# LayerNorm statistics emitted ahead of the modulation product, four wmod buffers, and K before V

## The edit

The statistics of x tiles 0 to 13, and the normalised tiles 0 to 11, are put on the lists ahead of the modulation product, in three quarter buffers instead of one (two of them in the place that `k_fm` and `v_tm` take later). The first two `wk` blocks are loaded there too. `wmodb` has four buffers. After `modall` come quarters 0 and 1 of the transposes, then tiles 12 to 15, then quarters 2 and 3. The `wv` load and the `wo` cast now stand behind the memsets, which wait for the last transpose. K is projected before V.

```diff
+    xhq2 = sb("xhq2", [128, 4, D], BF16, off=O_KV + 16384)
+    xhq3 = sb("xhq3", [128, 4, D], BF16, off=O_KV)
-    wmodb = sb("wmodb", [128, 2, 3072], BF16, off=O_A)
+    wmodb = sb("wmodb", [128, 4, 3072], BF16, off=O_A)
...
+    XHB = [xhq, xhq2, xhq3, xhq2]
...
+    for tc in range(14):
+        emit_xload(tc)
+        emit_stats(tc)
+        if tc < 12:
+            emit_xhat(tc)
+
+    wk_ld = {}
+    for kh in (0, 1):
+        ev("gp", lambda e, kh=kh: e.dma_start(
+            wblk[:, kh, :, :],
...
     for g in range(4):
         for kc in range(NCD):
-            par = kc % 2
+            par = kc % 4
             idx = g * NCD + kc
-            wfree = [(c_pe, chunk_done[idx - 2])] if idx >= 2 else []
+            wfree = [(c_pe, chunk_done[idx - 4])] if idx >= 4 else []
...
+    emit_trq(0)
+    emit_trq(1)
+    TRQ1 = ln_tr_done[2]
+    emit_xhat(12, extra=[(c_tr, TRQ1)])
+    emit_xhat(13, extra=[(c_tr, TRQ1)])
+    emit_xload(14)
+    emit_stats(14)
+    emit_xhat(14, extra=[(c_tr, TRQ1)])
+    emit_xload(15)
+    emit_stats(15)
+    emit_xhat(15, extra=[(c_tr, TRQ1)])
+    emit_trq(2)
+    emit_trq(3)
...
+    ev("gp", lambda e: e.memset(k_fm[:, :, 0:512], 0.0), inc=c_gp,
+       waits=[(c_tr, LN1_TR)])
+    ev("gp", lambda e: e.memset(v_tm[:, 0:4, :], 0.0), inc=c_gp)
+    PADS = c_gp.n
+
+    ev("gp", lambda e: e.dma_start(
+        wv_rs[:, :, :], wv.rearrange("(c p) n -> p c n", p=128)),
+       sc=dWv, waits=[(c_tr, ln_tr_done[1])])
     ev("gp", lambda e: e.dma_start(wo16, wo), sc=dCn)
...
+    for kh in range(HK):
+        par = kh % 2
+        if kh < 2:
+            ld = wk_ld[kh]
+        else:
+            ev("gp", lambda e, kh=kh, par=par: e.dma_start(
+                wblk[:, par, :, :],
...
+               sc=dWb[par], waits=[(c_pe, kh_done[kh - 2])])
...
     for tc in range(NTC):
...
-                    w0 = [(dCn, WV_OK), (c_ev, H1_EV)] + bw(bk)
+                    w0 = [(dWv, WV_OK)] + bw(bk)
```

More of the change, by code:

```diff
@@ L164, in build @@
     dCn = C("dCn", 16)
-    dWm = [C("dWm0", 16), C("dWm1", 16)]
+    dWm = [C("dWm0", 16), C("dWm1", 16), C("dWm2", 16), C("dWm3", 16)]
     dWb = [C("dWb0", 16), C("dWb1", 16)]
@@ L179, in build @@
     dOL = [C("dO0", 16), C("dO1", 16), C("dO2", 16), C("dO3", 16)]
+    dWv = C("dWv", 16)
     c_pe = C("c_pe")
@@ L292, in build, with emit_xload, emit_stats @@
     VEC_EV = c_ev.n
+    XHB = [xhq, xhq2, xhq3, xhq2]
+    ln_tr_done = [0] * 9
+    xld = {}
+    xh_done = {}
+    def emit_xload(tc):
+        par = tc % 2
+        rel = [(c_sq, tc - 1), (c_vxh, tc - 1)]
+        ev("sy", lambda e, tc=tc, par=par: e.dma_start(
+            s_x1[:, par, :], xin[tc * 128:(tc + 1) * 128, :]),
+           sc=dX[par], waits=rel)
+        xld[tc] = (dX[par], dX[par].n)
+    def emit_stats(tc):
+        par = tc % 2
+        nx = xld[tc]
+        ev("ve", lambda e, tc=tc, par=par: e.reduce_sum(
+            sumx[:, tc:tc + 1], s_x1[:, par, :], AX.X),
+           waits=[nx], sc=c_ve)
+        ev("se", lambda e, tc=tc, par=par: e.activation(
+            sq1[:, :], s_x1[:, par, :], AF.Square, bias=0.0, scale=1.0,
+            accum_out=ssq[:, tc:tc + 1]),
+           sc=c_sq, waits=[nx])
+        ev("ve", lambda e, tc=tc: e.tensor_scalar(
+            smean[:, tc:tc + 1], sumx[:, tc:tc + 1], INV_D, None, ALU.mult),
+           waits=[(c_sq, tc + 1)], sc=c_ve)
+        ev("ve", lambda e, tc=tc: e.tensor_scalar(
+            svar[:, tc:tc + 1], ssq[:, tc:tc + 1], INV_D, EPS, ALU.mult,
+            ALU.add), sc=c_ve)
+        ev("ve", lambda e, tc=tc: e.tensor_tensor(
+            tmpa[:, tc:tc + 1], smean[:, tc:tc + 1], smean[:, tc:tc + 1],
+            ALU.mult), sc=c_ve)
+        ev("ve", lambda e, tc=tc: e.tensor_tensor(
+            svar[:, tc:tc + 1], svar[:, tc:tc + 1], tmpa[:, tc:tc + 1],
+            ALU.subtract), sc=c_ve, inc=c_vst)
+        ev("se", lambda e, tc=tc: e.sqrt(ssd[:, tc:tc + 1], svar[:, tc:tc + 1]),
+           inc=c_ssd, waits=[(c_vst, c_vst.n)])
+        ev("ve", lambda e, tc=tc: e.reciprocal(srstd[:, tc:tc + 1],
+                                               ssd[:, tc:tc + 1]),
+           inc=c_vr, waits=[(c_ssd, c_ssd.n)])
@@ new lines, in emit_xhat @@
+    def emit_xhat(tc, extra=()):
+        par = tc % 2
+        q4 = tc % 4
+        qq = tc // 4
+        buf = XHB[qq]
+        ev("ve", lambda e, tc=tc, par=par, q4=q4, buf=buf: e.tensor_scalar(
+            buf[:, q4, :], s_x1[:, par, :], smean[:, tc:tc + 1],
+            srstd[:, tc:tc + 1], ALU.subtract, ALU.mult),
+           inc=c_vxh, waits=[(c_vr, c_vr.n)] + list(extra))
+        if q4 == 3:
+            xh_done[qq] = c_vxh.n
+    for tc in range(14):
[3 more added lines that the diff above has]
+            emit_xhat(tc)
@@ L294, in build @@
+    wk_ld = {}
+    for kh in (0, 1):
+        ev("gp", lambda e, kh=kh: e.dma_start(
+            wblk[:, kh, :, :],
+            wk[:, kh * 128:(kh + 1) * 128].rearrange("(c p) n -> p c n",
+                                                     p=128)),
+           sc=dWb[kh])
+        wk_ld[kh] = dWb[kh].n
     chunk_done = {}
@@ L361, in build @@
     MASKS_OK = dCn.n
[L363 to L427, removed]
@@ new lines, in emit_trq @@
+    def emit_trq(qq):
+        buf = XHB[qq]
+        for dc in range(NCD):
+            bk = dc % 2
+            for t4 in range(4):
+                w0 = []
+                if t4 == 0:
+                    w0 = [(c_vxh, xh_done[qq]), (dCn, ID_OK)] + bw(6 + bk)
+                ev("pe", lambda e, t4=t4, dc=dc, bk=bk, buf=buf: e.matmul(
+                    bankf(6 + bk)[:, t4 * 128:(t4 + 1) * 128],
+                    buf[:, t4, dc * 128:(dc + 1) * 128], id_bf[:, :],
+                    start=(t4 == 0), stop=(t4 == 3)),
+                   inc=(c_tr if t4 == 3 else None), waits=w0)
+            ev("se", lambda e, dc=dc, bk=bk, qq=qq: e.activation(
+                h1[:, dc, qq * 512:(qq + 1) * 512], bankf(6 + bk),
+                AF.Identity, bias=modall[:, dc:dc + 1],
+                scale=modall[:, 16 + dc:17 + dc]),
+               inc=c_ev, waits=[(c_tr, c_tr.n), (c_mod, 1)])
+            brel(6 + bk, c_ev)
+        ln_tr_done[qq + 1] = c_tr.n
@@ L428, in build @@
+    emit_trq(0)
[11 more added lines that the diff above has]
+    emit_trq(3)
     H1_EV = c_ev.n
     LN1_TR = c_tr.n
-    ev("gp", lambda e: e.memset(k_fm[:, :, 0:512], 0.0), inc=c_gp)
+    ev("gp", lambda e: e.memset(k_fm[:, :, 0:512], 0.0), inc=c_gp,
+       waits=[(c_tr, LN1_TR)])
@@ L437, in build @@
         wv_rs[:, :, :], wv.rearrange("(c p) n -> p c n", p=128)),
-       sc=dCn, waits=[(c_tr, LN1_TR)])
-    WV_OK = dCn.n
+       sc=dWv, waits=[(c_tr, ln_tr_done[1])])
+    WV_OK = dWv.n
+    ev("gp", lambda e: e.dma_start(wo16, wo), sc=dCn)
+    WO16_OK = dCn.n
     pj = 0
+    kh_done = {}
+    for kh in range(HK):
[5 more added lines that the diff above has]
+                wblk[:, par, :, :],
+                wk[:, kh * 128:(kh + 1) * 128].rearrange("(c p) n -> p c n",
+                                                         p=128)),
+               sc=dWb[par], waits=[(c_pe, kh_done[kh - 2])])
+            ld = dWb[par].n
+        for tt in range(4):
+            bk = 2 + pj % 4
+            for kc in range(NCD):
+                w0 = []
+                if kc == 0:
+                    w0 = [(dWb[par], ld), (c_ev, H1_EV)] + bw(bk)
+                ev("pe", lambda e, par=par, tt=tt, kc=kc, bk=bk: e.matmul(
+                    bankf(bk), wblk[:, par, kc, :],
+                    h1[:, kc, tt * 512:(tt + 1) * 512],
+                    start=(kc == 0), stop=(kc == NCD - 1)),
+                   inc=(c_pe if kc == NCD - 1 else None), waits=w0)
+            ev("ve", lambda e, kh=kh, tt=tt, bk=bk: e.tensor_copy(
+                k_fm[:, kh, 512 + tt * 512:512 + (tt + 1) * 512], bankf(bk)),
+               inc=c_ve, waits=[(c_pe, c_pe.n), (c_gp, PADS)])
+            brel(bk, c_ve)
+            pj += 1
+        kh_done[kh] = c_pe.n
     for tc in range(NTC):
@@ L456, in build @@
         pj += 1
[L457 to L482, removed]
+    VK_EV = c_ve.n
     h_done = {}
@@ L486, in build @@
         par = h % 2
-        wfree = [(c_pe, h_done[h - 2])] if h >= 2 else [(c_pe, kh_done[2 + par])]
+        wfree = [(c_pe, h_done[h - 2])] if h >= 2 else [
+            (c_pe, kh_done[2 + par])]
         ev("gp", lambda e, h=h, par=par: e.dma_start(
@@ L511, in build @@
         qev_done[h] = c_ev.n
-    VK_EV = c_ve.n
     Q_EV = c_ev.n
```

## The computation

```python
mod = (_silu(c) @ wmod).reshape(8, 6, 1, -1)        # wmod: 2048 x 12288, f32
sa, ca, ga, sb, cb, gb = (mod[:, i] for i in range(6))
h = _layernorm(x, axis=-1) * (1 + ca) + sa
x = x + ga * attention(h, Wq, Wk, Wv, Wo)           # 16 heads, 4 KV heads, window 512
h = _layernorm(x, axis=-1) * (1 + cb) + sb
x = x + gb * ffn(h)                                 # 2048 -> 6144 -> 2048
```

## Where the time went without the edit

| what | value |
|---|---|
| measured time, median of 2 runs | 4124.22 us |
| profiled execution, its own time | 4119.1 us |
| its span, slowest core | 4117.6 us |
| TensorE matmul busy | 3271.9 us (79%) |
| `wmod` loads | 64, 7.7 us each from issue to landing (median) |
| share of the 16 DMA engines busy, 100 to 300 us | 0.73 |
| x loads of the first LayerNorm | 16, 4.7 / 4.8 / 70.9 us to landing (min / median / max) |
| busy in 410 to 660 us: `h1` evictions on ScalarE | 46.4 us |
| busy there: x row sums and `xhq` on VectorE | 36.5 and 21.5 us |
| the four `wk` loads | 6.2 / 12.7 / 20.4 us to landing, the first two issued right behind `wv` |
| Q projection, TensorE | 771.1 to 992.2 us, idle 0.4 us |

### One profiled run, no edit

One profiled execution on the slowest core, in us unless ns is written; L12 is line 12 of the kernel. 1 busy time (PEld: TensorE's weight loads), 2 busy tenths in 40 slices (PEclk: granted clock), 3 DMA queues, 4 the chain that ended last, 5 costly groups with the idle time before them and its releaser, 6 DMA issues.

```text
span 4117.6 us, 48784 instructions; the slowest of 8 cores (4101.9 to 4117.6 us)
## 1 busy us (share of the span) xinstructions
PE 3271.9 (79%) x16778; PEld 1537.8 (37%) x16778; DVE 805.3 (20%) x1682; ACT 773.2 (19%) x1329; POOL 477.1 (12%) x664
## 2 busy tenths in 40 slices
PE   3444026998666666996999969999969999699999
PEld 0100013444334343443444434444434444344444
DVE  0000141101555555002111130111131101311111
ACT  0000051013555555122110011110021100211100
POOL 1000000002444444200000100000000001000000
PEclk7555557999888888997999989999979999799999
DMA  6777832339999999712222431223322223222232
GB/s 122 131 126 133 120 107 39 36 37 80 106 105 107 105 107 109 91 37 72 75 75 85 128 110 62 77 77 108 128 72 77 75 87 128 95 72 77 77 115 101
DMA packets 475306, 377.76 MB, mean 92 GB/s; under 512 B 384928, under 2 KB 387680, under 8 KB 470720
## 3 DMA queue, kind: packets, MB, share of 16 engines
q0 software_dynamic: 372928, 181.67, 37.3%
q1 hardware_dynamic: 102144, 192.97, 14.4%
HBM read 505.40 MB, written 62.96 MB: 138 GB/s over the span
## 4 chain that ended last, share of the span: by engine, by line
PE 74%; DMA 8%; issue 7%; DVE 6%; ACT 3%; another core or an unknown queue 2%; DVEq 0%; ACTq 0%; POOL 0%; POOLq 0%; SPq 0%
PE PSf L819 16%; PE PSf L881 16%; PE PSf L829 16%; DMA wmodb<-wmod 7%; PE PSf L499 5%; PE PSf L652 5%; PE PSf L552 2%; PE PSf L535 2%; PE PSf L311 2%; PE PSf L566 2%; PE PSf L448 1%; PE PSf L472 1%; PE PSf L539 1%; ACT s_p L600 1%
## 5 line engine op out<-in xcount | busy, mean ns | idle before, releaser
L819 PE MATMUL PSf<-h,g 128*128 128x512 bf16 x3072 | 704.2, 383 | 4.5 <-ACT h L791 4.5
L829 PE MATMUL PSf<-h,u8w 128*128 128x512 bf16 x3072 | 694.4, 379 | 0.0
L881 PE MATMUL PSf<-fuse,d 128*128 128x512 bf16 x3072 | 677.9, 381 | 8.0 <-DVE fuse L846 8.0
L819 PEld LDWEIGHTS PSf<-h,g 128*128 128x128 fp8e4 x3072 | 302.7, 99 | 374.4 <-issue 18.7
L829 PEld LDWEIGHTS PSf<-h,u8w 128*128 128x128 fp8e4 x3072 | 300.5, 98 | 362.5
L881 PEld LDWEIGHTS PSf<-fuse,d 128*128 128x128 fp8e4 x3072 | 299.2, 98 | 362.0 <-issue 16.6
L846 DVE SCALAR_TENSOR_TENSOR fuse<-PSf,gsus,sy 128x512 bf16<-128x512 f32 x192 | 144.2, 751 | 1254.9 <-ACT sy L841 1254.9
L841 ACT ACTIVATE sy<-PSf,gsus 128x512 bf16<-128x512 f32 x192 | 132.1, 688 | 1164.1 <-PE PSf L829 1164.1
L311 PE MATMUL PSf<-wmodb,csi 128*1 128x512 bf16 x384 | 164.7, 596 | 222.1 <-DMA wmodb<-wmod 208.2
L535 PE MATMUL PSf<-k_fm,q_fm 128*128 128x512 bf16 x256 | 114.3, 446 | 209.0 <-ACT s_p L600 202.9
L922 POOL DMA_DIRECT2D s_xe<-x x64 | 34.6, 541 | 1919.2 <-DVE fuse L846 1713.0
(11 more groups left out here) (105 smaller groups left out, 2238.7 us busy)
## 6 DMA issues: line engine op xcount, KB each, us to landing
wmodb<-wmod POOLq DMA_DIRECT2D x64, 768.0 KB, 7.7
g<-g_scr SPq DMA_DIRECT2D x192, 256.0 KB, 2.6
u8w<-u_scr SPq DMA_DIRECT2D x192, 256.0 KB, 2.9
d<-d_scr SPq DMA_DIRECT2D x64, 768.0 KB, 4.5
s_x<-x SPq DMA_DIRECT2D x16, 1024.0 KB, 4.8
s_u<-x SPq DMA_DIRECT2D x16, 1024.0 KB, 6.3
s_xe<-x POOLq DMA_DIRECT2D x64, 256.0 KB, 3.4
y<-x3p POOLq DMA_DIRECT2D x64, 256.0 KB, 3.6
```

Of the source, the lines that this page charges most:

```text
L819: ev("pe", lambda e, par=par, kc=kc: e.matmul(bankf(0 + par), g8[:, par, :].rearrange("p (c n) -> p c n", c=16)[:, kc, :].bitcast(F8), h2[ ...
L829: ev("pe", lambda e, par=par, kc=kc: e.matmul(bankf(2 + par), u8w[:, par, :].rearrange("p (c n) -> p c n", c=16)[:, kc, :].bitcast(F8), h2 ...
L881: ev("pe", lambda e, par=par, m=m_, dbk=dbk: e.matmul(bankf(dbk), d8[:, par, :].rearrange("p (a n) -> p a n", a=NM)[:, m, :].bitcast(F8), ...
```

## On the chip

The edit saved 2.2% of the run time.

The changed kernel takes 0.9776 of the time of the kernel before, with a 95% interval of 0.9764 to 0.9788: some 92 us less, near 4030 us against 4122 us. The forecast was 4004 us in a range of 3945 to 4062 us: the direction was right, the gain a quarter smaller than the 120 us foreseen.

A forecast was written before the change was run, and what follows sets the result against it. The prediction took wmod loads, held back by two buffers, to bound the kernel until 420 us, then the first LayerNorm until 640 us. K starting 188 us earlier, less a 68 us wait, gave 120 us: 4004 us, range 3945 to 4062 us.

The forecast's parts named there:

- the 120 us foreseen: Whole kernel: K starts 188 us earlier than V did, less a 68 us wait in K; attention and the rest unchanged.
- K would wait near 68 us: K projection: after two blocks it waits for wk blocks 2 and 3 behind the wo cast, if that queue is in order.
- a LayerNorm that was to shrink to 85 us: After the product: transposes start 11 us later, four 14 us quarters, some 17 us for tiles 12 to 15; h1 near 470 us.
- the length of the modulation product: Modulation product: with four buffers later groups take about 77 us instead of 97, ending near 385 us instead of 420.
- The first group: Modulation product: statistics and two wk loads beside it make its first group end near 150 us instead of 126.
- a tile of x: Under the product: each tile's statistics cost about 3 us of DMA time for x.
- the rival: wmod loads: memory shared by 8 cores already sets 6.1 us a chunk, buffers give nothing; about 4060 us; within 2%: 0.16.

## Review

### Why the prediction was right, and where it missed

**The main cause.** The kernel gains 92 us because the front of the program, which waits for loads, is packed more densely, chiefly in two parts of like size: the LayerNorm's statistics run under the modulation product, and the product's loads have four buffers. With the row statistics put back behind the modulation product the changed kernel took 4065.5 us (median), and with two `wmod` buffers instead of four 4073.1 us (one time), against about 4030 us: 36 and 43 us. The rest is the load of `wv`, which took 17.5 us to land and held up V before and does so no more, since K goes first; that part was read from the trace and not run alone. 36 + 43 + 17 us make 96 us, against 92 measured. Each part was taken out of the changed kernel with the others in place, so that the sum comes near is a check and not a proof: no run adds one part alone to the kernel before.

**What it gives back, right.** The prediction held that the cast of `wo` would stand ahead of the last two K weight blocks in one queue, served in order, and that K would wait near 68 us. The trace shows one wait of 67.2 us. Its parts came near too: `wv` took 16.6 us (forecast 15), the cast landed 75 us after it (71), and K's first two blocks covered 30 us. The 15 and 71 us alone, less two blocks of 14 us, make only 58; the forecast does not say where the other 10 us come from, so a wait right to 1 us is in part luck. With the cast moved behind the Q weights, and nothing else, the changed kernel took 0.963 of the time of the kernel before instead of 0.978 (3958.1 us at best), and these blocks landed 6.5 us after their issue instead of 74. The Trainium skill, page "DMA: Bandwidth & Descriptors", section "Queues, rings and completion order", says that each DMA engine goes round the queues that have work, a packet at a time. This trace agrees in so far as loads on two queues go side by side; DMA view of core 1, 34 to 152 us (columns: queue, packets, MB, share of the 16 engines):

```profile
q0 software_dynamic: 2477, 12.58, 66.2%
q1 hardware_dynamic: 1728, 12.58, 31.2%
```

There the x loads on the hardware queue landed after 13 us (median), whereas a load behind the cast in the cast's own queue waited for nearly the whole cast. But another queue is no escape from the cast. In the kernel before, the x loads stood on the hardware queue beside it (core 6, 431 to 520 us; the software queue had 272 packets for 8.39 MB and 79.5%):

```profile
q1 hardware_dynamic: 432, 3.15, 11.6%
```

They got 11.6% of the engines and landed up to 70.9 us after their issue. The cast's packets were 31 KB each there and those of x 7 KB, which would fit turns by packet; no run varied the packet size.

**The same price stood in the kernel before.** There the cast ran beside the first LayerNorm and kept two x tiles waiting 47.7 and 18.7 us. With the cast moved away from there, and nothing else changed, the kernel before fell to 4057.9 us in its best run (ratio 0.988, interval 0.983 to 0.993). The prediction counted the end of these waits as gain, without naming them, inside a LayerNorm that was to shrink to 85 us, and the new wait as loss; both are there, and they cancel (66 us against 67). The change moved the cast's cost from one wait into another.

**LayerNorm, right.** From the product's end to the start of the projections some 85 us were forecast (385 to 470 us); 82.0 us came on core 1, where 242.7 us stood before on the same core. Of these 161 us the two waits that ended are some 66, `wv` is 17, and the statistics moved under the product are 75.

**The mis-sized term.** The term that failed is the length of the modulation product. The forecast was 77 us for each later group of 16 chunks, 4.3 us a chunk and some 8 us for the start, so that the product would end near 385 us. A group took 85 us, and the product ended at 409 us in the mean of cores 0 to 3, only 8 us earlier than before (417), where 35 had been forecast. The 4.3 us was the distance of two landings in a stretch in which the DMA engines were idle for a quarter of the time. With four loads in flight a chunk took 4.8 us; the start was sized right, since 85 less 16 x 4.8 us leaves 8 us, in which the next loads stand behind the store of the group before. These 24 us (409 less 385) are most of the 28 by which the gain fell short of 120. The first group was sized better: it was to end near 150 us, and its copy started at 154.3 us on core 1, 29 us later than before; a tile of x took 3.1 us of the engines there (31.2% of 118 us for 12 tiles), as forecast.

**The other side.** The prediction named one way to gain almost nothing: that memory sets the rate already and four buffers change nothing. That did not come true; with two buffers in the changed kernel a group took 97 us again. But the rival held a part of the truth: with four loads in flight the DMA engines are busy for 95.7% of the time, and the loads themselves set the rate. Whether the engines or the memory behind them is the limit no run here separates.

### What to carry to other kernels

Before a stage is moved under another, add up the DMA time of both: 14 tiles of x under a product that waits for loads cost it 35 us of the 75 us that they saved. Look at what large transfer runs ahead of or beside each load that is needed soon: the cast of `wo` held up the loads behind it in its own queue for most of its length, and x loads on another queue for up to 70.9 us; behind the last load that TensorE needed soon it cost no time that the runs show. And take a transfer's rate for a sum from a stretch in which the engines are kept busy, not from the distance of two landings in a half-idle one.

### What the runs showed of the hardware that was not expected

A chunk's cost in DMA engine time is not a constant. The DMA view of core 1 over 16 chunks each (12.6 MB landed as bf16; columns: queue, packets, MB, share of the 16 engines), before from 128 to 220 us and after from 160 to 240 us:

```profile
q0 software_dynamic: 2330, 12.60, 77.3%
```

```profile
q0 software_dynamic: 2304, 12.58, 95.7%
```

That is 0.773 x 92 / 16 = 4.4 us a chunk with two in flight and 0.957 x 80 / 16 = 4.8 us with four. The changed kernel with two buffers shows 4.4 us again (77.1% of 80 us for 14 chunks, 172 to 252 us), so it is the loads in flight and not the rest of the change. `wmod` is read as f32, twice the bytes that land, so the second stretch reads 25.2 MB in 80 us, 315 GB/s. In the first group, with x beside it (37.7 MB read from 34 to 152 us), it was 320 GB/s with the engines busy for 97.4%. Two mixes of loads with the same read rate point to a limit on reading rather than one of the queue. The stretch with the cast fits if what is written back to memory is counted too: from 492 to 590 us some 23.1 MB were read for `wv`, `wk` and `wo` and 8.4 MB written, by estimate 321 GB/s. No run here had one core alone, so what sets the rate stays open. The Trainium skill, page "HBM Reference", section "Specifications (TRN2)", gives about 358 GB/s for each of two cores that share a memory domain. The two read rates here lie 11 to 12% below that.
